# Matmuls over zeros ahead of the first products, high parts first within a product, and another order of steps

**Profile.** How to read it: one execution, slowest core, us unless ns; L and a number is a source line. 1 busy time by engine, 2 the same in 40 slices (tenths; PEclk the granted TensorE clock), 3 DMA queues, 4 the chain that set the end, 5 groups by cost and what they waited for, 6 DMA issues and landing times.

```text
span 190.6 us, 2696 instructions; the slowest of 8 cores (187.6 to 190.6 us)
## 1 busy us (share of the span) xinstructions
PE 153.7 (81%) x952; PEld 122.2 (64%) x952; DVE 110.5 (58%) x252; ACT 109.4 (57%) x195; POOL 101.0 (53%) x76
## 2 busy tenths in 40 slices
PE   0269995897968696866897899999999997799870
PEld 0167874775857474645665586888788985578650
DVE  1286697899799969995261664531122037724573
ACT  2467799999888478932357637215655243426310
POOL 8779991000039857660562795513797852925511
PEclk9999999699999969988999999999999999999999
DMA  5997173000003643693033345340345652000002
GB/s 154 264 290 195 42 208 124 2 2 3 0 0 101 183 107 110 175 268 112 0 112 113 97 133 206 113 114 0 110 127 203 206 138 99 0 0 0 0 1 109
DMA packets 6208, 20.12 MB, mean 106 GB/s; under 512 B 690, under 2 KB 1074, under 8 KB 6196
## 3 DMA queue, kind: packets, MB, share of 16 engines
q1 hardware_dynamic: 6196, 19.96, 35.2%
HBM read 19.43 MB, written 0.52 MB: 105 GB/s over the span
## 4 chain that ended last, share of the span: by engine, by line
PE 55%; DVE 15%; ACT 13%; POOL 7%; issue 6%; DMA 2%; POOLq 0%; ACTq 0%; DVEq 0%
PE bank L291 32%; PE bank L862 12%; PE bank L299 8%; POOL weights_hi_lo L372 6%; ACT probs L472 5%; DVE bn_stats L552 2%; ACT weights_hi_lo L424 2%; DMA x<-x 2%; DVE minus_max L608 2%; ACT probs_hi L480 2%; DVE xT_hi_lo L569 1%; PE bank L829 1%; ACT qT L463 1%; ACT xT_hi_lo L428 1%; DVE probs_lo L613 1%
## 5 line engine op out<-in xcount | busy, mean ns | idle before, releaser
L372 POOL TENSOR_TENSOR weights_hi_lo<-weights_raw,weights_hi_lo 128x1024 fp32r<-128x1024 f32 (+1 forms) x33 | 77.4, 2359 | 41.0 <-ACT weights_hi_lo L424 40.9
L291 PE MATMUL bank<-weights_hi_lo,xT_hi_lo 128*128 128x512 f32 (+1 forms) x336 | 77.2, 373 | 9.2 <-DVE xT_hi_lo L569 3.1
L291 PEld LDWEIGHTS bank<-weights_hi_lo,xT_hi_lo 128*128 128x128 f32 x336 | 56.6, 196 | 21.4 <-issue 5.3
L424 ACT ACTIVATE weights_hi_lo<-weights_raw 128x1024 fp32r<-128x1024 f32 (+1 forms) x35 | 36.0, 1045 | 13.2 <-PE bank L862 7.0
L862 PE MATMUL bank<-weights_hi_lo,hT_hi_lo 128*128 128x512 f32 (+1 forms) x138 | 37.6, 406 | 1.9 <-DVE hT_hi_lo L688 1.9
L862 PEld LDWEIGHTS bank<-weights_hi_lo,hT_hi_lo 128*128 128x128 f32 (+1 forms) x138 | 25.5, 193 | 8.3 <-DVE hT_hi_lo L688 3.0
L365 POOL TENSOR_TENSOR back_rstd<-back_mean_var,minus_half 128x1 f32<-128x1 f32 x8 | 4.4, 548 | 36.7 <-DVE back_mean_var L554 36.7
L472 ACT ACTIVATE probs<-bank,minus_max 128x128 f32<-128x128 f32 (+1 forms) x64 | 22.8, 454 | 0.1
L688 DVE TENSOR_TENSOR hT_hi_lo<-bank,hT_hi_lo 128x512 fp32r<-128x512 f32 (+3 forms) x14 | 8.2, 594 | 24.6 <-ACT hT_hi_lo L504 23.2
L480 ACT ACTIVATE probs_hi<-bank 128x512 f16<-128x512 f32 x24 | 14.7, 613 | 7.6 <-PE bank L299 6.1
L613 DVE TENSOR_TENSOR probs_lo<-bank,probs_hi 128x512 f16<-128x512 f32 x24 | 16.3, 683 | 2.5 <-ACT probs_hi L480 2.4
(11 more groups left out here) (102 smaller groups left out, 183.7 us busy)
## 6 DMA issues: line engine op xcount, KB each, us to landing
weights_raw<-w SPq DMA_DIRECT2D x34, 512.0 KB, 4.4
x<-x SPq DMA_DIRECT2D x2, 256.0 KB, 4.7
late_rows<-rows SPq DMA_DIRECT2D x1, 512.0 KB, 5.8
out<-x SPq DMA_DIRECT2D x2, 256.0 KB, 2.1
weights_raw<-w SPq DMA_DIRECT2D x1, 256.0 KB, 4.4
constants_f<-cf SPq DMA_DIRECT2D x1, 147.0 KB, 3.1
constants_bf<-cb SPq DMA_DIRECT2D x1, 64.0 KB, 8.2
local_point<-rows SPq DMA_DIRECT2D x1, 64.0 KB, 4.2
```

What stands on the lines that cost most here:

```text
L291: ins = pe.matmul(bank, xT[t][:, a, k * P:(k + 1) * P], weight(name, k, b, per_pair), start=first and k == 0 and n == 0, stop=final and k ...
L372: pool.tensor_tensor(ring[:, i % RING, 1, 0:n], raw[:, i % RAW, 0:n], ring[:, i % RING, 0, 0:n].bitcast(F32), ALU.subtract).then_inc(w_lo, 1)
L424: act.activation(ring[:, i % RING, 0, 0:n], raw[:, i % RAW, 0:n], ACT.Copy).then_inc(w_hi, 1)
```

**Old kernel.**

| what | value |
|---|---|
| time, median of 3 runs | 192.81 us (192.31 to 193.11) |
| time of the profiled execution | 192.45 us |
| its span on the slowest core | 190.6 us |
| TensorE busy | 153.7 us, 81% |
| VectorE busy | 110.5 us, 58% |
| ScalarE busy | 109.4 us, 57% |
| GpSimd busy | 101.0 us, 53% |
| mean granted TensorE clock, slowest core | 0.972 |
| chain that ended last | TensorE 55%, VectorE 15%, ScalarE 13%, GpSimd 7% |

**Task.**

```python
x = x + _layernorm(_L0_attn_ref(_layernorm(x), w_qkv, b_qkv, w_dense, b_dense))
x = x + _layernorm(_L0_ffn_ref(_layernorm(x), base_W, gate_W, lora_A, lora_B))
x = x + _layernorm(_L1_attn_ref(_layernorm(x), up_w, gate_w, local_point, ..., ffn_down_w))
x = x + _layernorm(_L1_ffn_ref(_layernorm(x), w12, b12, w3, b3))
```

**Patch.** Three things change together.

1. VectorE clears a new tile of 128x512 and TensorE multiplies it with itself into a bank that is not yet used, in 20 steps `warm` of one 128x512 matmul each: 6 ahead of the first transposes, 8 between these and the first product, the others among the first products up to the first query transposes of tile 0.
2. A product over four blocks is no longer done block by block with three matmuls each. It is done in four portions: high by high and high by low of blocks 0 and 1 (4 matmuls), the same of blocks 2 and 3 (4), then low by high of blocks 0 and 1 (2) and of blocks 2 and 3 (2). The key and value product, the query product, the product behind attention, those of the last block and the down products wait for the high part first, and for the low part only ahead of the portion that reads it. The expert, base, up-gate and first gated products still wait for both parts at their start. The count of matmuls in a product is unchanged.
3. ORDER is replaced as a whole, for all engines.

```diff
 ORDER = """
-stats.0 lntr.0 kv.0 kv.0.1 norm.0 xlo.0 kv.0.2 kv.0.3 xhi.0 q.0 w.0 bias.0 lntr.1 q.0.1 stats.1 w.1 w.2 q.0.2
-norm.1 q.0.3 evac.0 xhi.1 kv.1 bias.0.1 ktr.0 q.1 ropek.0 xlo.1 kv.1.1 rope.0 qlo.0 w.3 w.4 q.1.1 qhi.0 kv.1.2
...
+stats.0 norm.0 xhi.0 w.0 bias.0 warm.0 warm.1 stats.1 w.1 warm.2 w.2 norm.1 warm.3 warm.4 bias.0.1 xlo.0 ropek.0
+warm.5 lntr.0 warm.6 rope.0 xlo.1 xhi.1 evac.0 w.3 w.4 qhi.0 qlo.0 warm.7 kkeep.0 ropek.1 max.0 warm.8 warm.9
+warm.10 max.1 evac.1 qkeep.0 warm.11 max.2 warm.12 qkeep.0.1 w.5 qkeep.0.2 warm.13 max.3 kv.0 exp.0 warm.14
+rope.1 exp.1 kkeep.1 exp.2 warm.15 plo.0 kv.0.1 q.0 kv.0.2 phi.0 phi.1 exp.3 plo.1 kv.0.3 lntr.1 q.0.1 qhi.1
...
+        HALVES = (((0, 0, 0), (0, 0, 1), (1, 0, 0), (1, 0, 1)), ((2, 0, 0), (2, 0, 1), (3, 0, 0), (3, 0, 1)),
+                  ((0, 1, 0), (1, 1, 0)), ((2, 1, 0), (3, 1, 0)))
...
-        def product(pe, bank, t, name, k, done, per_pair=2, first=True, final=True):
+        def product(pe, bank, t, name, n, lo_done, count, done, per_pair=2, final=True):
...
+            passes = HALVES[n]
+            for x, (k, a, b) in enumerate(passes):
+                if n < 2 and x == 0 and k % per_pair == 0:
+                    split_wait(pe, PAIR[name] + k // per_pair)
+                if n == 2 and x == 0 and lo_done is not None:
+                    pe.wait_ge(lo_done[t], count)
                 ins = pe.matmul(bank, xT[t][:, a, k * P:(k + 1) * P], weight(name, k, b, per_pair),
...
+            dve.memset(idle[:, :].bitcast(F32), 0.0).then_inc(warm_ready, 1)
...
             def dense(t, k):
                 if k == 0:
-                    pe.wait_ge(clo_done[t], 1)
-                product(pe, Ob[t][:, :], t, "dense", k, None, final=False)
+                    pe.wait_ge(chi_done[t], 1)
+                product(pe, Ob[t][:, :], t, "dense", k, clo_done, 1, None, final=False)
...
                 if f == 0:
+                    pe.wait_ge(hhi_done[t], 4 + c)
+                if f == (0 if c == 2 else 2):
                     pe.wait_ge(hlo_done[t], 4 + c)
...
+            def warm(i):
+
+                pe.matmul(Sb[0][:, :], idle[:, 0:P], idle[:, :], start=True, stop=True, skip_group_check=True)
+
+            pe.wait_ge(warm_ready, 1)
```

More of the change, by code:

```diff
@@ L69 @@
 ORDER = """
-stats.0 lntr.0 kv.0 kv.0.1 norm.0 xlo.0 kv.0.2 kv.0.3 xhi.0 q.0 w.0 bias.0 lntr.1 q.0.1 stats.1 w.1 w.2 q.0.2
-norm.1 q.0.3 evac.0 xhi.1 kv.1 bias.0.1 ktr.0 q.1 ropek.0 xlo.1 kv.1.1 rope.0 qlo.0 w.3 w.4 q.1.1 qhi.0 kv.1.2
-kkeep.0 evac.1 qkeep.0 qkeep.0.1 q.1.2 ropek.1 max.0 kv.1.3 qtr.0 w.5 max.1 qtr.0.1 qtr.0.2 scores.0 scores.1
-rope.1 q.1.3 qkeep.0.2 ktr.1 max.2 max.3 probt.0 exp.0 scores.2 exp.1 kkeep.1 probt.1 plo.0 phi.0 max.4
-qkeep.0.3 plo.1 qtr.0.3 scores.3 exp.2 max.5 scores.4 phi.1 probt.2 plo.2 max.6 scores.5 exp.3 scores.6 phi.2
@@ new lines @@
+warm.5 lntr.0 warm.6 rope.0 xlo.1 xhi.1 evac.0 w.3 w.4 qhi.0 qlo.0 warm.7 kkeep.0 ropek.1 max.0 warm.8 warm.9
+warm.10 max.1 evac.1 qkeep.0 warm.11 max.2 warm.12 qkeep.0.1 w.5 qkeep.0.2 warm.13 max.3 kv.0 exp.0 warm.14
+rope.1 exp.1 kkeep.1 exp.2 warm.15 plo.0 kv.0.1 q.0 kv.0.2 phi.0 phi.1 exp.3 plo.1 kv.0.3 lntr.1 q.0.1 qhi.1
+qkeep.0.3 q.0.2 q.0.3 ktr.0 max.4 warm.16 warm.17 qlo.1 kv.1 kv.1.1 q.1 warm.18 phi.2 kv.1.2 plo.2 max.5 exp.4
+phi.3 ctx.1 kv.1.3 max.6 exp.5 phi.4 exp.6 qkeep.1 warm.19 qtr.0 qtr.0.1 qtr.0.2 scores.0 exp.7 plo.3 ktr.1
@@ new lines @@
+scores.1 max.7 phi.5 q.1.1 q.1.2 scores.2 scores.3 q.1.3 probt.0 probt.1 qkeep.1.1 scores.4 plo.4 qtr.0.3 phi.6
+ctx.3 exp.8 phi.7 probt.2 max.8 plo.5 max.9 plo.6 probt.3 ctx.5 orders.0 exp.9 qkeep.1.2 phi.8 exp.10 chi.0
+scores.5 plo.7 phi.9 max.10 pv.0 ctx.7 plo.8 max.11 plo.9 pv.1 phi.10 clo.0 max.12 scores.6 probt.4 w.6 qtr.1
+qkeep.1.3 pv.2 scores.7 qtr.1.1 pv.3 probt.5 scores.8 probt.6 pv.4 scores.9 exp.11 plo.10 qtr.1.2 probt.7
+bstat.0 pv.5 scores.10 probt.8 w.7 phi.11 pv.6 exp.12 pv.7 exp.13 max.13 scores.11 plo.11 qtr.1.3 back.0 w.8
@@ new lines @@
+probt.9 phi.12 ctxtr.0 phi.13 exp.14 max.14 norm.0.1 exp.15 scores.12 xhi.0.1 plo.12 probt.10 max.15 dense.0
+dense.0.1 dense.0.2 plo.13 dense.0.3 probt.11 exp.16 w.9 pv.8 scores.13 probt.12 scores.14 phi.14 phi.15
+probt.13 max.16 ctx.11 exp.17 xlo.0.1 w.10 max.17 max.18 pv.9 plo.14 scores.15 plo.15 pv.10 pv.11 route.0 plo.16
+exp.18 phi.16 max.19 hlo.0 pv.12 scores.16 w.11 hhi.0 phi.17 plo.17 lntr.0.1 max.20 pv.13 plo.18 probt.14
+probt.15 scores.17 scores.18 base.0 moeh.0 moeh.0.1 moeh.0.2 moeh.0.3 phi.18 probt.16 base.0.1 probt.17
@@ new lines @@
+bstat.0.1 max.21 pv.14 base.0.2 scores.19 exp.19 back.0.1 moet.0 scores.20 fix.0.1 exp.20 plo.19 w.12 phi.19
+phi.20 base.0.3 pv.15 exp.21 norm.0.2 probt.18 max.22 plo.20 moed.0 ctx.15 xlo.0.2 scores.21 exp.22 xhi.0.2 w.13
+scores.22 probt.19 phi.21 pv.16 probt.20 pv.17 scores.23 w.14 max.23 exp.23 plo.21 probt.21 phi.22 pv.18
+lntr.0.2 ctx.19 pv.19 tayin.0 tayin.0.1 tayin.0.2 tayin.0.3 pv.20 w.15 powers.0 probt.22 phi.23 g.0 plo.22
+plo.23 probt.23 ctx.23 hlo.0.1 hhi.0.1 tayt.0 clo.1 pv.21 bstat.1 chi.1 w.16 back.1 pv.22 w.17 hhi.0.2 pv.23
@@ new lines @@
+g.0.1 norm.1.1 ctxtr.1 dense.1 hlo.0.2 xhi.1.1 xlo.1.1 dense.1.1 dense.1.2 route.1 dense.1.3 tayd.0 tayd.0.1
+w.18 g.0.2 fix.1.1 hhi.1 tayt.0.1 g.0.3 tayd.0.2 w.19 tayd.0.3 hlo.1 bstat.1.1 u.0 lntr.1.1 tayd.0.4 silu.0
+tayd.0.5 moeh.1 w.20 moeh.1.1 moeh.1.2 hmul.0 moeh.1.3 hhi.0.3 base.1 base.1.1 back.1.1 base.1.2 hlo.0.3 w.21
+base.1.3 moet.1 u.0.1 moed.1 norm.1.2 u.0.2 u.0.3 xhi.1.2 tayd.0.6 htr.0 xlo.1.2 powers.1 d.0 d.0.1 g.0.4
+hlo.1.1 lntr.1.2 d.0.2 d.0.3 g.0.5 hhi.1.1 tayin.1 tayin.1.1 tayin.1.2 tayin.1.3 w.22 hhi.1.2 g.0.6 g.1 g.1.1
@@ new lines @@
+hlo.1.2 silu.1 g.1.2 g.0.7 tayt.1 g.1.3 u.1 u.1.1 w.23 tayd.1 hmul.1 tayd.1.1 u.1.2 tayt.1.1 silu.0.1 tayd.1.2
+tayd.1.3 u.1.3 u.0.4 tayd.1.4 hmul.0.1 htr.1 w.24 tayd.1.5 tayd.1.6 u.1.4 hhi.1.3 d.1 hlo.0.4 w.25 d.1.1 u.0.5
+fix.0.2 u.0.6 w.26 hmul.1.1 g.1.4 w.27 u.0.7 u.1.5 g.1.5 htr.0.1 g.1.6 g.1.7 hhi.0.4 u.1.6 d.0.4 u.1.7 g.0.8
+silu.1.1 w.28 g.0.9 u.0.8 u.0.9 g.0.10 g.0.11 u.0.10 hlo.1.3 silu.0.2 u.1.8 d.0.5 w.29 d.1.2 u.0.11 hmul.0.2
+d.0.6 w.30 g.1.8 u.1.9 hhi.1.4 htr.1.1 d.1.3 htr.0.2 hhi.0.5 d.0.7 hlo.0.5 w.31 silu.1.2 u.1.10 g.1.9 hlo.1.4
@@ new lines @@
+g.1.10 hhi.1.5 bstat.0.2 u.1.11 d.0.8 hmul.1.2 d.0.9 g.1.11 d.1.4 back.0.2 d.1.5 d.1.6 htr.1.2 w.32 hlo.1.5
+norm.0.3 fix.1.2 d.1.7 d.1.8 bstat.1.2 d.1.9 xlo.0.3 lntr.0.3 g.0.12 u.0.12 u.0.13 u.0.14 xhi.0.3 back.1.2
+norm.1.3 g.0.13 g.0.14 xlo.1.3 xhi.1.3 lntr.1.3 w.33 silu.0.3 g.0.15 u.0.15 hmul.0.3 w.34 u.1.12 hhi.0.6 hlo.0.6
+g.1.12 u.1.13 htr.0.3 g.1.13 silu.1.3 hhi.1.6 fix.1.3 hmul.1.3 u.1.14 hlo.1.6 g.1.14 g.1.15 u.1.15 d.0.12 d.0.13
+bstat.0.3 htr.1.3 d.0.14 back.0.3 d.0.15 d.1.12 bstat.1.3 d.1.13 d.1.14 back.1.3 d.1.15 fix.0.3
@@ L150, in build @@
         lp = sb(top, "local_point", [P, P], F32)
+        idle = sb(top, "warm_up_zeros", [P, H], F32R)
         cf = sb(top, "constants_f32", list(cons_f.shape), F32)
@@ L229, in build @@
         s_init = sem("init")
+        warm_ready = sem("warm_up_zeros_ready")
         bias_hi, bias_done = sem("bias_hi"), sem("bias_parts")
@@ L284, in weight @@
             return ring[:, (PAIR[name] + k // per_pair) % RING, a, (k % per_pair) * n:(k % per_pair + 1) * n]
-        def product(pe, bank, t, name, k, done, per_pair=2, first=True, final=True):
-            if k % per_pair == 0:
-                split_wait(pe, PAIR[name] + k // per_pair)
-            for n, (a, b) in enumerate(PASSES):
+        def product(pe, bank, t, name, n, lo_done, count, done, per_pair=2, final=True):
[5 more added lines that the diff above has]
+                    pe.wait_ge(lo_done[t], count)
                 ins = pe.matmul(bank, xT[t][:, a, k * P:(k + 1) * P], weight(name, k, b, per_pair),
-                                start=first and k == 0 and n == 0, stop=final and k == KT - 1 and n == 2,
+                                start=n == 0 and x == 0, stop=final and n == 3 and x == 1,
                                 skip_group_check=True)
-            if k == KT - 1 and done:
+            if n == 3 and done:
                 ins.then_inc(done[t], 1)
@@ L743, in lntr @@
             def lntr(t, n):
+                if n == 0:
+                    pe.wait_ge(s_cf, 16)
                 pe.wait_ge(xn_ready[t], n + 1)
@@ L754, in kv @@
                 if k == 0:
-                    pe.wait_ge(xlo_done[t], 1)
+                    pe.wait_ge(xhi_done[t], 1)
                 bank = PTb[t][:, 0:2 * KW]
-                product(pe, bank, t, "kv", k, None, per_pair=4, final=False)
+                product(pe, bank, t, "kv", k, xlo_done, 1, None, per_pair=4, final=False)
                 if k == KT - 1:
@@ L762, in q @@
             def q(t, k):
-                product(pe, Ob[t][:, :], t, "q", k, None, final=False)
+                if k == 0:
+                    pe.wait_ge(xhi_done[t], 1)
+                product(pe, Ob[t][:, :], t, "q", k, xlo_done, 1, None, final=False)
```

(33 more changed lines are left out.)

**Predicted.** TensorE, busy all the time from 120 to 140 us, was taken as the bound there, with gains only ahead and behind: 192.8 - 0.8 - 1.0 - 0.4 = 190.6 us, within 187.5 to 193.2 us.

**Outcome.** Run time went down by 3.7%.

| | before | after |
|---|---|---|
| time, median | 192.71 us (192.31 to 193.11, 4 runs) | 185.51 us (184.73 to 186.51, 4 runs) |
| ratio to before | | 0.9629 (95%: 0.9575 to 0.9684) |
| profiled execution, its time | 192.45 us | 185.90 us |
| its span on the slowest core | 190.6 us (core 4) | 184.1 us (core 0) |
| spans of the eight cores | 187.6 to 190.6 us | 182.6 to 184.1 us |

All ratios in this document are of the fast executions alone; the kernel with filled waits had one slow execution (200.14 us, four cores at a granted clock of 0.86 to 0.89), which is left out. TensorE is busy as long as before with 20 matmuls more, so the gain is in idle time and pace.

The account below looks back on a forecast made before the run.

Parts of the forecast that it names:

- 0.8 us at the start: First products: matmuls over zeros bring them to 2.4 GHz, saving 1.4 and 0.6 us, of which 0.8 us counted.
- 1.0 us for two low-part waits: Behind attention (0.70 us) and ahead of the last block (0.66 us): high parts first removes low-part waits, 1.0 us together.
- 0.4 us in the tail: Tail: tile 1's gated product, 1.04 us, stands beside eight matmuls of tile 0 instead of six, saving 0.4 us.
- nothing for the order: Whole kernel: the new order of steps by itself was given no gain, as no row prices it.
- the 194.0 us case: Attention starts a microsecond later, idle stretches lower TensorE's clock: about 194.0 us; slower by over 0.5% had chance 0.15.
- The warning that the low part behind the second weight pair would hold back the key and value product: Start: first activation's low part, behind the query weights' low part, delays the key and value product's end; no size given.
- The full middle stage: From 120 to 140 us: TensorE busy all 20.00 us; only fewer or faster matmuls help, the change brings neither.

**Why the prediction was wrong.**

The forecast was 190.6 us, with three terms: 0.8 us at the start, 1.0 us for two low-part waits, 0.4 us in the tail, and nothing for the order. The direction was right; the kernel took 185.51 us against 192.71 us.

**The main cause.** The new order of steps, together with products that start on high parts, shortens the work behind the first scores: from 161.6 to 154.3 us, 7.3 us in the mean of the eight cores, which is the whole gain. The start gains nothing. The table has the start of the first score matmul and the time from there to the start of the last residual update, over the cores of each profiled execution.

| kernel | cores | first scores start | from there to the last update |
|---|---|---|---|
| before | all 8 | 23.97 to 24.98 us | 159.96 to 162.25 us |
| old order, three waits filled with zeros | all 8 | 23.92 to 25.00 us | 158.75 to 158.93 us |
| old order, zeros ahead alone | the 4 that kept 1.00 | 24.78 to 25.15 us | 158.73 to 158.82 us |
| old order, high parts first alone | the 1 that kept 1.00 | 25.69 us | 159.03 us |
| new order, early low-part waits in four products | all 8 | 31.12 to 31.93 us | 157.31 to 157.50 us |
| new order, early low-part waits in the later two | all 8 | 25.80 to 28.00 us | 157.41 to 157.54 us |
| changed, without the zeros | all 8 | 25.71 to 26.91 us | 154.22 to 154.37 us |
| changed | all 8 | 24.48 to 26.05 us | 154.23 to 154.36 us |

Three steps lead from 161.6 to 154.3 us. The first is the clock: before, TensorE ran at 0.50 for stretches of attention on every core (33 to 37, 67 to 71 and 84 to 87 us on the slowest), behind waits of 1.7 to 2.0 us. It costs 2.8 us in the mean and 3.3 us on the slowest core, 162.12 against 158.8 us. That this is a cost by itself was shown by filling just these waits with 20 matmuls over zeros in the old order, with no wait taken away: 189.28 us against 193.67 us on the same chip, ratio 0.9784 (0.9707 to 0.9860). The new order removes it even without the late low-part waits: in the two kernels with early ones, none of the 16 cores fell in attention. The second step is 1.4 us of shorter work at full clock, 158.8 to 157.4 us, from the order together with the down products that start on high parts. The third is 3.1 us, 157.4 to 154.3 us, from the late low-part waits of the product behind attention and of the last block. High parts first in the old order, in portions of 2, 2, 4 and 4 matmuls, made the kernel slower: 195.94 us, ratio 1.0167 (1.0134 to 1.0200).

**"For the order I count nothing by itself, as no row prices it": the step that failed.** Behind the first scores the order is worth 4.2 us before any late wait there, 2.8 us of clock and 1.4 us of work that it shares with the down products. The clock line of the profile before showed that there was something to win: two slices at 6 and two at 8 in tenths of full speed. I took falls of the clock as a threat (the 194.0 us case) and not as time that another order could give back. The order also decides what the other terms are worth, and the sum took them as independent. With all low-part waits at their old places the new order is a loss, 195.69 us, ratio 1.0159 (1.0127 to 1.0191), as first scores then start 7.0 us later than before.

**Zeros ahead of the products, 0.8 us.** The pace changed as forecast: eight 128x512 matmuls took 2.90 us without zeros and 1.90 us with them. What it brings depends on what stands behind. In the old order the zeros brought nothing (192.87 us, ratio 1.0003, 0.9980 to 1.0025). In the new order, taking them out cost 1.9 us (187.36 against 185.51 us), as there the start is longer: first scores at 26.4 us in the mean of the eight cores without zeros, at 25.0 us with them, at 24.6 us before. So the start as a whole lost 0.4 us, and 1.4 us on the slowest core of the changed kernel (26.05 us), where the clock fell again from 16 to 18 us. The warning that the low part behind the second weight pair would hold back the key and value product came true, its bias matmul starting at 16.08 us on that core, where before it started at 14.05 us.

**High parts first, 0.70 + 0.66 us read as 1.0 us.** Mis-sized, and incomplete. With the low-part waits put back in the product behind attention and in the last block, the changed kernel without zeros went from ratio 0.9729 to 0.9899, 3.3 us. The two waits that had been priced, of tile 1's product behind attention and of the last block, came to 0.71 us each. The larger part, 1.75 us, is the same wait of tile 0, which the sum left out. A wait is as long as the queue of the engine that ends it: there the low part takes 0.68 us, but VectorE came to it 1.12 us after the high part was done, as it had a step of the probabilities in front, and the product started 1.86 us after the high part and not 0.05 us.

**Tail, 0.4 us.** The priced wait went: TensorE had waited 0.47 us for tile 1's gated product, and now eight matmuls of tile 0 run beside it and it waits for nothing. But tile 0's gated product now stands beside a subtraction of weights on GpSimd and takes 1.90 us in place of 0.69 us, and TensorE waits 0.91 us for it. From the start of the last layernorm of tile 1 to the last update it took 18.71 us before and 18.56 us after: 0.15 us.

**The full middle stage.** 20.00 of 20.00 us from 120 to 140 us in both kernels, as forecast: there the change brings nothing.

**What stays open.** Why one wait lets the clock fall and another does not. It is not the length of the wait alone: before, every core had the wait of 1.7 us near 30 us, and six of eight fell behind it; in the old order with zeros ahead, core 1 had the same waits, 1.74 us (to 31.66 us) and 1.84 us (to 82.10 us), and kept 1.00; and in the new order a wait of 1.7 us was put back behind attention of tile 0 and no core fell. So that the new order keeps the clock up because two of its waits are shorter (1.9 to 0.9 us and 1.9 to 1.3 us) is not shown. Not separated either is what the order alone has of the 1.4 us. And the portions of the change, 4, 4, 2 and 2 matmuls, were not tried in the old order.

**What to carry to other kernels.**

Read the clock line slice by slice and on every core before pricing a change: a stretch at 0.50 behind a short wait has a price beyond the wait, and a few matmuls over zeros in that wait are a cheap test of it. A late wait pays only with an order that uses it, and the order then depends on it; undoing one of the two alone says little about what it was worth. Price a wait by when the queue of the engine that ends it comes to it, not by how long that engine's instruction takes. And split the span at a fixed event, here the first scores: the part behind it agreed within 0.2 us over the eight cores of a kernel that kept its clock, where the starts differed by up to 2.2 us.

**What the runs showed of the hardware.**

- Waits of 1.7 to 2.0 us in attention, where TensorE was busy 27.63 of 34 us and 20.43 of 28 us, were followed by stretches of some 3 to 8 us at a granted clock of 0.50 in the kernel before, though not each time and not on each core. The old order with zeros ahead had, in one execution of one program, cores with two such stretches (190.0 to 190.3 us) and cores without (187.3 to 187.7 us).
- A wait of 1.7 us ahead of another product, in the new order, was followed by a granted clock of 1.00 on all eight cores.
- Matmuls over zeros were enough to keep the clock up: with 20 of them in three waits, seven of eight cores showed 1.00 through attention, and the ratio was 0.9784.
- 14 matmuls over zeros ahead do not make the clock safe: in the kernel after, core 0 still shows 0.50 from 16 to 18 us, behind a wait of 2.06 us, and its first scores came at 26.05 us, against 24.50 us on core 3.
- In the kernel before, the granted clock reads 1.00 from 10 to 18 us, where 128x512 matmuls take 427 ns at first and 232 ns later: the column does not show the slow pace of the start.
- On VectorE the product of two 128x512 float32 tiles in SBUF took 1.90 us beside a subtraction of weights on GpSimd, and 0.69 us without one.
